# Loads of a shared expert's rows moved to SP's queue, with five buffers, and the last stores issued by SP

### What is the reference?

```python
# x: (4, 1024, 512); fx = layernorm(x) as (4096, 512); E = 8, K = 2
shared_out = _swiglu(fx @ w_shared_in) @ w_shared_out
probs = jax.nn.softmax(fx @ w_gate + gate_bias, axis=-1)
top_val, top_idx = jax.lax.top_k(probs, K)
wdense = zeros((S, E)).at[arange(S)[:, None], top_idx].add(top_val)
hid = _swiglu(fx @ w1_shared)
routed_out = 0
for e in range(E):
    routed_out = routed_out + wdense[:, e:e + 1] * (hid @ w2[e])
return x + (shared_out + routed_out)
```

### Which lines change?

In the first stage, the load of x for a tile's sum goes from ScalarE's queue to SP's, with five buffers `acc` and not four; the sums of the later stages use these five and three chunks of `w_in`. SP asks for a routed weight with every second tile (t = 1, 3, ... 15) and no longer with each of the tiles 1 to 8, and the splits of the weights on ScalarE, VectorE and POOL are spread in the same way. The stores to `y` of the last 12 tiles are issued by SP, five tiles behind its loads, and no longer by POOL; those of the first 20 tiles stay on POOL.

```diff
--- before.py
+++ after.py
@@ -2006,7 +2006,7 @@
 
     tiles = TOK // P
     FIRST = PART_TILES[0]
-    RING, OUTS, WAYS, SUMS, STAGES, LAG = 4, 4, Plan.WAYS, Plan.SUMS, 3, 4
+    RING, OUTS, WAYS, SUMS, STAGES, LAG, ACCS, BEHIND = 4, 4, Plan.WAYS, Plan.SUMS, 3, 4, 5, 5
     ROUTED = FIRST
     SHARED = ROUTED + sum(ROUTED_TILES)
     STARTS = [ROUTED, ROUTED + ROUTED_TILES[0]]
@@ -2025,8 +2025,8 @@
         src = [sb(f"src{i}", [P, D]) for i in range(RING)]
         h = [[sb(f"h_{part}{i}", [P, DC, P], F32R) for part in parts] for i in range(2)]
         made = [sb(f"made{i}", [P, D]) for i in range(RING)]
-        acc = [sb(f"acc{i}", [P, D]) for i in range(RING)]
-        sums = [a[:, :] for a in acc] + [w_in[2][:, c, :] for c in range(SUMS - RING)]
+        acc = [sb(f"acc{i}", [P, D]) for i in range(ACCS)]
+        sums = [a[:, :] for a in acc] + [w_in[2][:, c, :] for c in range(SUMS - ACCS)]
         turn_ps = [ps(f"turn_ps{i}", [P, DC, P]) for i in range(2)]
         out_ps = [ps(f"out_ps{i}", [P, D]) for i in range(OUTS)]
 
@@ -2040,9 +2040,10 @@
         high, low = sem("high"), sem("low")
         multiplied = sem("multiplied")
         kept, rows_out = sem("kept"), [sem(f"rows_out{i}") for i in range(RING)]
-        part_in, part_out = [sem(f"part_in{i}") for i in range(RING)], [sem(f"part_out{i}") for i in range(RING)]
+        part_in, part_out = [sem(f"part_in{i}") for i in range(ACCS)], [sem(f"part_out{i}") for i in range(ACCS)]
         part_made = sem("part_made")
         sum_in, sum_out = [sem(f"sum_in{i}") for i in range(SUMS)], plan.sum_out
+        last_out = [sem(f"last_out{i}") for i in range(SUMS)]
         drawn, weighted, summed = sem("drawn"), sem("weighted"), sem("summed")
 
         def split_low(eng, e):
@@ -2057,6 +2058,12 @@
                     body(RING * n + i, (first + i) % RING, (first + i) // RING + n)
             for i in range(whole * RING, count):
                 body(i, (first + i) % RING, (first + i) // RING)
+
+        def parts_stored(slot):
+            return len(range(slot, FIRST, ACCS))
+
+        def sums_stored(slot, first, end):
+            return sum(t % SUMS == slot for t in range(first, end))
 
         def rows_stored(part, slot):
             return sum((ROUTED + n) % RING == slot for n in range(sum(ROUTED_TILES[:part + 1])))
@@ -2080,19 +2087,31 @@
                     sp.dma_start(src[slot][:, :], sorted_in[ds(row, P), :]).then_inc(src_in[slot], 16)
 
                 def load_sum(t):
-                    if t >= SUMS:
-                        sp.wait_ge(sum_out[t % SUMS], 16 * (t // SUMS))
+                    if t - SUMS >= FIRST:
+                        sp.wait_ge(last_out[t % SUMS], 16 * sums_stored(t % SUMS, FIRST, t))
+                    elif t >= SUMS:
+                        sp.wait_ge(sum_out[t % SUMS], 16 * sums_stored(t % SUMS, 0, t))
                     source = shared_t if t < FIRST else x_t
                     sp.dma_start(sums[t % SUMS], one(source, t)).then_inc(sum_in[t % SUMS], 16)
 
+                def load_part(t):
+                    if t >= ACCS:
+                        sp.wait_ge(part_out[t % ACCS], 16 * (t // ACCS))
+                    sp.dma_start(acc[t % ACCS][:, :], one(x_t, t)).then_inc(part_in[t % ACCS], 16)
+
+                def store_last(t):
+                    sp.wait_ge(summed, t + 1)
+                    sp.dma_start(one(y_t, t), sums[t % SUMS]).then_inc(last_out[t % SUMS], 16)
+
                 for t in range(FIRST):
                     load_shared(t, t)
-                    if t >= 1 and t <= E:
-                        load_weight(t - 1)
+                    load_part(t)
+                    if t % 2 and t // 2 < E:
+                        load_weight(t // 2)
                 sp.wait_ge(plan.padded, 16 * E * PARTS)
                 through(sp, ROUTED, ROUTED_TILES[0], lambda i, slot, turn: load_routed(0, i, slot))
-                for st in part_out:
-                    sp.wait_ge(st, 16 * (FIRST // RING))
+                for slot, st in enumerate(part_out):
+                    sp.wait_ge(st, 16 * parts_stored(slot))
                 for i in range(ROUTED_TILES[1]):
                     load_routed(1, i, (STARTS[1] + i) % RING)
                     if i in COMBINED_BY:
@@ -2100,6 +2119,12 @@
                 for t in range(FIRST, tiles):
                     load_shared(SHARED + t - FIRST, t)
                     load_sum(t)
+                    if t - BEHIND >= FIRST:
+                        store_last(t - BEHIND)
+                for t in range(tiles - BEHIND, tiles):
+                    store_last(t)
+                for slot, st in enumerate(last_out):
+                    sp.wait_ge(st, 16 * sums_stored(slot, FIRST, tiles))
 
             @block.gpsimd
             def _(pool):
@@ -2123,12 +2148,10 @@
                         at = bass.IndirectOffsetOnAxis(plan.fetch[:, k, t:t + 1], 0)
                         pool.indirect_dma_start(out=fetched(t, k), out_offset=None, in_=sorted_out[part],
                                                 in_offset=at).then_inc(plan.gathered[t % WAYS], 16)
-                    if t >= WAYS:
+                    if t >= WAYS and t - WAYS < FIRST:
                         store_sum(t - WAYS)
-                for t in range(tiles - WAYS, tiles):
-                    store_sum(t)
-                for st in sum_out:
-                    pool.wait_ge(st, 16 * (tiles // SUMS))
+                for slot, st in enumerate(sum_out):
+                    pool.wait_ge(st, 16 * sums_stored(slot, 0, FIRST))
 
             @block.tensor
             def _(pe):
@@ -2186,14 +2209,9 @@
 
             @block.scalar
             def _(act):
-                def load_part(t):
-                    if t >= RING:
-                        act.wait_ge(part_out[t % RING], 16 * (t // RING))
-                    act.dma_start(acc[t % RING][:, :], one(x_t, t)).then_inc(part_in[t % RING], 16)
-
                 def store_part(t):
                     act.wait_ge(part_made, t + 1)
-                    act.dma_start(one(shared_t, t), acc[t % RING][:, :]).then_inc(part_out[t % RING], 16)
+                    act.dma_start(one(shared_t, t), acc[t % ACCS][:, :]).then_inc(part_out[t % ACCS], 16)
 
                 def high_shared(g):
                     slot = g % RING
@@ -2230,16 +2248,12 @@
                 act.sem_inc(kept, OUTS)
                 for st in rows_out:
                     act.sem_inc(st, 16)
-                for t in range(2):
-                    load_part(t)
                 for t in range(FIRST):
                     high_shared(t)
                     if t >= 2:
                         store_part(t - 2)
-                    if t + 2 < FIRST:
-                        load_part(t + 2)
-                    if t >= 2 and t < E + 2:
-                        high_weight(t - 2)
+                    if t >= 4 and t % 2 == 0 and t // 2 - 2 < E:
+                        high_weight(t // 2 - 2)
                 high_routed(0, ROUTED % RING)
                 for t in (FIRST - 2, FIRST - 1):
                     store_part(t)
@@ -2264,9 +2278,9 @@
                                       words(h[slot % 2][0][:, :, :]), ALU.subtract).then_inc(low, 1)
 
                 def add_part(t):
-                    dve.wait_ge(part_in[t % RING], 16 * (t // RING + 1))
+                    dve.wait_ge(part_in[t % ACCS], 16 * (t // ACCS + 1))
                     dve.wait_ge(multiplied, t + 3)
-                    dve.tensor_tensor(acc[t % RING][:, :], out_ps[t % OUTS][:, :], acc[t % RING][:, :],
+                    dve.tensor_tensor(acc[t % ACCS][:, :], out_ps[t % OUTS][:, :], acc[t % ACCS][:, :],
                                       ALU.add).then_inc(part_made, 1)
 
                 def draw(t):
@@ -2292,8 +2306,8 @@
                 for t in range(FIRST):
                     if t + 1 < FIRST:
                         low_shared(t + 1)
-                    if t >= 2 and t < E + 2 and t % 2 == 0:
-                        split_low(dve, t - 2)
+                    if t >= 4 and t % 4 == 0 and t // 2 - 2 < E:
+                        split_low(dve, t // 2 - 2)
                     add_part(t)
                 through(dve, ROUTED, ROUTED_TILES[0], lambda i, slot, turn: low_routed(ROUTED + i, slot))
                 for i in range(ROUTED_TILES[1]):
```

### Where does the old version spend its time?

The page is one execution under the profiler, slowest core; times in us unless marked ns, Lnnn a source line. Parts: engine busy times, 40 slices in busy tenths (PEclk is TensorE's granted clock), DMA queues, the critical chain, the costliest instruction groups (busy, mean ns, idle before and its releaser), DMA issues. The chain is left out here.

```text
span 4218.2 us, 64155 instructions
## 1 busy us (share of the span) xinstructions
PE 3875.3 (92%) x19160; PEld 2539.3 (60%) x19161; DVE 2435.6 (58%) x6239; ACT 1430.2 (34%) x1752; POOL 1497.3 (35%) x822
## 2 busy tenths in 40 slices
PE   4999999979968699999999999999996899986997
PEld 3888888868856344444444444444442687765875
DVE  5444444434446577888878787878883434324234
ACT  2222122222212154554545454544443222112332
POOL 1000000000000366667776666667774221321034
PEclk7999999989979699999999999999997899998998
DMA  3100100045534522122222222222202432336477
GB/s 130 35 32 30 37 30 30 33 154 186 182 131 157 117 42 45 37 45 43 52 53 52 53 52 53 53 53 50 52 6 72 150 103 100 120 107 218 164 286 271
DMA packets 222911, 381.48 MB, mean 90 GB/s; under 512 B 16936, under 2 KB 101448, under 8 KB 222668
## 3 DMA queue, kind: packets, MB, share of 16 engines
q1 hardware_dynamic: 191596, 301.34, 24.8%
q0 software_dynamic: 14080, 46.15, 2.9%
q10 hardware_dynamic: 16992, 30.94, 2.0%
HBM read 229.71 MB, written 148.66 MB: 90 GB/s over the span
## 5 line engine op out<-in xcount | busy, mean ns | idle before, releaser
L1384 DVE CUSTOM_DVE_ANT_0 xa_unread<-xa_mx_ps,mask_q 128x402 bf16<-128x402 f32 x2048 | 1065.2, 574 | 369.8 <-PE xa_mx_ps L1249 197.1
L1351 ACT ACTIVATE xa_prob<-xa_scores 128x1024 f32<-128x1024 f32 (+1 forms) x832 | 835.0, 1023 | 860.7 <-PE xa_scores L1267 850.4
L1229 POOL TENSOR_TENSOR xa_sums<-xa_sums,xa_prob 128x1024 f32<-128x1024 f32 x448 | 1056.4, 2378 | 40.5 <-POOL xa_sums L1229 29.1
L1249 PE MATMUL xa_mx_ps<-xa_kp,xa_qp 96*128 96x402 f32 x2048 | 876.2, 472 | 37.9 <-DMA xa_vg<-values 35.0
L1264 PE MATMUL xa_scores<-xa_qp,xa_kp 97*128 97x512 f32 (+1 forms) x1664 | 705.9, 461 | 14.7 <-issue 7.4
L1267 PE MATMUL xa_scores<-mask_t,ident_b 128*128 128x512 bf16 (+1 forms) x1664 | 650.6, 391 | 0.0
L1249 PEld LDWEIGHTS xa_mx_ps<-xa_kp,xa_qp 96*128 96x128 f32 x2048 | 383.7, 198 | 354.6 <-DVE xa_maxima L1384 286.4
L1276 PE MATMUL xa_o_ps<-xa_prob,xa_vg 128*32 128x512 f32 (+1 forms) x3328 | 450.3, 606 | 7.7 <-issue 7.7
L1264 PEld LDWEIGHTS xa_scores<-xa_qp,xa_kp 97*128 97x128 f32 (+1 forms) x1664 | 316.1, 190 | 159.6 <-ACT xa_prob L1351 88.9
L1267 PEld LDWEIGHTS xa_scores<-mask_t,ident_b 128*128 128x128 bf16 (+1 forms) x1664 | 163.4, 98 | 359.3 <-issue 341.8
L1229 POOL TENSOR_TENSOR xa_sums<-xa_prob 128x1024 f32<-128x1024 f32 x64 | 151.3, 2384 | 570.5 <-ACT xa_prob L1351 570.5
(11 more groups left out here) (277 smaller groups left out, 6151.9 us busy)
## 6 DMA issues: line engine op xcount, KB each, us to landing
xa_kp<-kT_high SPq DMA_DIRECT2D x32, 800.5 KB
ex_src<-sorted_in SPq DMA_DIRECT2D x78, 256.0 KB
sorted_out<-ex_made ACTq DMA_DIRECT2D x78, 256.0 KB
xa_qp<-qT_high SPq DMA_DIRECT2D x32, 512.0 KB
xa_kp<-kT_low SPq DMA_DIRECT2D x16, 800.5 KB
cxl_rows<-in_ctx SPq DMA_DIRECT2D x16, 768.0 KB, 5.8
values<-cxl_v SPq DMA_DIRECT2D x48, 256.0 KB
xa_vg<-values SPq DMA_DIRECT2D x16, 768.0 KB
```

What stands on the lines that cost most here:

```text
L1229: pool.tensor_tensor(sums[pr][:, :, :], left[pr][:, :, :], right[pr][:, :, :], ALU.add).then_inc(pool_added, 1)
L1249: pe.matmul(mx_ps[slot % 3][:, 0:MKEYS], qp[par][0:MAXROW, j, first:first + P], kp[par][0:MAXROW, j, MFIRST[kb]:MFIRST[kb] + MKEYS], start ...
L1351: act.activation(prob[ring][pr][0:keys, :, :], scores[pr][0:keys, :, :], ACT.Exp, scale=SCALE).then_inc(exped, 1)
L1384: dve.tensor_tensor_reduce(out=unread[slot % 2][:, :], in0=mx_ps[slot % 3][:, 0:MKEYS], in1=mask_q[:, half * QB + qt, MFIRST[kb]:MFIRST[kb ...
```

### What were the times without the change?

| | |
|---|---|
| time, median of 3 | 4221.7 us (4217.59 to 4229.83) |
| profiled execution | 4220.04 us, span 4218.2 us |
| mean granted TensorE clock | 0.956 |
| TensorE busy | 3875.3 us (92% of the span) |
| first part's shared tiles | about 3782 to 3896 us of the span |
| routed tiles, both parts | about 3896 to 4149 us |
| last 12 shared tiles | TensorE 4150.25 to about 4196 us, last store issued by POOL at 4206.84 us |

### What happened to the run time?

New time over old: 0.9957, so close to no change.

| | before | changed |
|---|---|---|
| time, median | 4223.5 us (4217.59 to 4229.83, 7 runs) | 4206.3 us (4196.02 to 4209.36, 7 runs) |
| ratio | | 0.9957, 95% interval 0.9945 to 0.9969 |
| profiled execution, its span | 4220.04 us, 4218.2 us | 4209.36 us, 4207.5 us |

The change makes the kernel 0.43% faster, about 18 us. The medians are 17.3 us apart. The two profiled executions are only 10.7 us apart in their spans, since that of the changed kernel is the slowest of its seven runs.

What follows compares the result with a forecast made beforehand. The prediction took traffic to bound the first 20 shared tiles after the change, and one-by-one row loads to slow the last twelve. Its sum was 4221.7 - 30 + 17, about 4208 us, range 4194 to 4222.

Steps and rivals of the forecast that it cites:

- The first stretch: The first part's 20 shared tiles, 114 us before: bound by traffic after the change, 84 us, so 30 us removed.
- single file: In the last twelve shared tiles, SP's row loads go one by one, the last at 4204.9 instead of 4185.83, 19 us later.
- The terms of the 7.2: Last twelve shared tiles, per tile: landing about 3.3 us, ScalarE's copy 0.65, split to combine 2.7, issue 0.45; estimated 7.2 us.
- Behind the last combination: At the kernel's end, POOL, free of the last stores, gives back about 2 us.
- -30 + 17: Whole kernel: 30 us removed in the first 20 shared tiles, 17 us added at the end, from 4221.7 to about 4208.
- The way to slower that was named: Tail row loads land in 5.5 us, rounds take 9.4, tail loses 28 us, first stretch gains only 14: 4236 us; slower 0.08.

### Why was the prediction right in direction and time, and where two of its terms missed?

**The main cause.** The kernel got 0.43% faster because the load of a tile's sum left ScalarE's queue, where its issue waited for the landing of an older store and held up the copy that feeds TensorE. ScalarE waited 65.6 us for such stores before and not at all in the changed kernel, where SP waits for them, 44.4 us. That shortened the 20 shared tiles of the first part from 110.2 to 86.7 us. About 5.5 of these 23.5 us are TensorE's own busy time (72.8 and 67.3 us for 244 matmuls), with the granted clock at 0.86 and not 0.81. With the load moved, these tiles took 88.3 us with the weights asked for early, as before, and 88.0 us with four buffers; with the spacing of the weights alone, and the load still on ScalarE's queue, they took 127.1 us and the kernel was 0.43% slower (4240.9 us). The move with neither of its companions wasn't tried, but each of them alone could be undone at 1.3 to 1.6 us of this stretch.

**The first stretch: 30 us predicted, 23.5 measured.** The prediction took the stretch to be bound by traffic once the load had moved: 74 us at the 369 GB/s of the first 17 us, and 10 us more for a slow start and for POOL's splits beside VectorE's. The changed kernel fits that, with 26.8 MB moved at 305 GB/s and the DMA engines 88% busy, where it was 239 GB/s before, and with a buffer fewer or the weights early the stretch was only 1.3 and 1.6 us longer. No run changed the traffic alone, so the bound is not shown. The size was off in the rate: 356 GB/s from 3800 to 3815 us, 317 from 3835 to 3855, and 178 in the last 18 us, where the DMA engines were only 56% busy. Part of the time went to VectorE and POOL beside each other. The timeline of the changed kernel, POOL, VectorE and TensorE:

```profile
...
3848.01 4.54 POOL L2051 TENSOR_TENSOR ex_wx_low<-ex_w_in,ex_wx_high 128x2048 fp32r<-128x2048 f32 x1 [12.70 <-ACT ex_wx_high L2230]
...
3846.91 0.69 DVE L2283 TENSOR_TENSOR ex_acc<-ex_out_ps,ex_acc 128x512 f32<-128x512 f32 x1 [0.40 <-PE ex_out_ps L46]
3848.49 4.62 DVE L2272 TENSOR_TENSOR ex_h_low<-ex_src,ex_h_high 128x512 fp32r<-128x512 f32 x1 [0.89 <-ACT ex_h_high L2220]
3853.02 0.68 DVE L2283 TENSOR_TENSOR ex_acc<-ex_out_ps,ex_acc 128x512 f32<-128x512 f32 x1
...
3853.25 0.47 PE L44 MATMUL ex_out_ps<-ws_high,ex_h_high 128*128 128x512 f32 x1 [3.59 <-DVE ex_h_low L2272]
...
```

A split of rows that takes 0.69 us by itself takes 4.62 us when POOL splits a weight from 3848.01 to 3852.55. It happens four times in the stretch, once for each of POOL's weights, and TensorE then idles for it, 3.0, 3.7, 3.6 and 2.9 us. The kernel before has four such splits too, of 4.57 to 4.60 us. The Trainium skill, page "SBUF — State Buffer", section "SBUF: two separate sides", says that a VectorE operation with two operands in SBUF and a GpSimd operation that reads SBUF exclude each other for the whole instruction. The trace agrees: the split ends at 3853.11, 0.6 us behind POOL's end. How the missing 6.5 us divide between the rate and these four splits was not measured by a run.

**The last stage: single file, predicted and met, somewhat shorter.** The prediction said that SP, now issuing the store of tile t-5 ahead of the row load of tile t+1, would ask for rows only after a combination that itself stands behind the split of the rows last asked for; a round of 7.2 us, and the last row load 19 us later. The last four rounds, from the row load at 4160.05 to the one at 4186.38, take 6.43, 6.67, 6.54 and 6.69 us, 6.6 on average; the round ahead of them took 8.1. The terms of the 7.2 add up to 7.1, and the one for the landing, 3.3 us, came from waits for stores and not from row loads; in the last five rounds ScalarE starts on the rows 2.6 to 2.9 us after they are asked for. Measured from the first sum of the stage, the last row load comes 17.2 us later than before (49.7 against 32.5 us), and the last combination 15.1 us. That order is the cause: with the stores seven tiles behind the loads, one number changed, the stage took 54.7 us and not 68.3, and the kernel 4192.3 us.

**Behind the last combination: 2 us predicted, 9.1 measured.** The prediction let POOL, free of the last stores, give back 2 us, and this term was too small by 7. It left out what the end waits for: 11.6 us lay behind the last combination before, of which 8.55 are a DRAIN, the instruction with which POOL closes its list, begun only after its own last store had landed (4209.2 of 4218.2 us; in those 9 us nothing moves). In the changed kernel POOL's last work is a gather, its DRAIN begins at 4197.28 and runs beside the last combinations and stores, and 2.5 us are left. With only the last four stores on SP, POOL still waited for its store of tile 27 until 4187.95 and drained until 4196.50, and that kernel gained nothing (4205.2 us against 4204.7 us with all stores on POOL).

**The sum.** Predicted was -30 + 17 = -13 us, about 4208, measured 4206.3. In the profiles the terms are -23.5 and +6.0, and +6.8 us from a start 1.4 us later and from 5.4 us in the routed tiles between. Those 5.4 go with TensorE's granted clock, which was 1.00 there before and for 10.2 us at 0.50 in the changed kernel. With nothing altered but the last stage's stores, now seven tiles behind, it was at 0.50 for 3.4 us, and the stretch took 260.0 us where the changed kernel took 264.3 and the kernel before 258.9. Two misses, 6.5 us too much gained and 11 us too much lost, stood against each other, so that the forecast came within 2 us of the measured time is luck. The way to slower that was named, rows landing in 5.5 us all through the last stage, did not come: the first two loads that ScalarE waited for took 5.3 and 4.3 us, the last five 2.6 to 2.9 us (issued at 4166.48, ScalarE starts at 4169.33). That fits with less traffic around them (200 GB/s from 4149 to 4196 us, where it was 257), which no run tested.

### What carries over to other kernels?

A transfer whose issue waits for a landing belongs on a queue with nothing urgent behind it; moving it off the engine that feeds TensorE gained 23.5 of 110 us here, while spreading the weights without moving it lost 17. When a store is put among the loads of one queue, follow its semaphore back: if it depends on the newest load, the loads go in single file, and two more tiles of distance gave back 13.6 us. At a kernel's end, let POOL be done early: in these runs its last wait set the end as soon as it came late, whichever queue stored last.

### What did the runs show of the hardware that was not expected?

POOL's closing DRAIN takes 8.2 to 8.6 us when POOL's list ends with a wait for its own stores (8.55 in the kernel before, 8.55 with all stores on POOL, 8.23 with the last four on SP). It takes 9.9 us in the changed kernel, where gathers were still being issued in its first 1.5 us. In that kernel SP's took 0.007 us, ScalarE's 0.66, VectorE's 0.79 and TensorE's 2.99. In the changed kernel both ends meet: POOL's DRAIN is over at 4207.21 and SP sees its last store landed at 4207.1, so an earlier last store alone would bring almost nothing. What POOL does in those 8.5 us, and whether a kernel without gathers or stores on its queue has them, stays open.
